# Local attention's first batch normalised and projected inside the last steps of linear attention

## The edit

Batch 0's normalisation, transpose and q, k, v projections leave local attention and become a class `First`, whose parts are called between the last steps of linear attention on each engine. Its buffers, and those of `Route`, which hold its queries and keys, are now allocated for both stages, at the other end of SBUF. ScalarE's steps behind the last batch are written out in a new order (the next-to-last output rows ahead of a router row, the turned rows ahead of the copy to H). The wait for the stored score rows moves from linear attention's end to the load at local attention's start. In local attention the first scores' maxima now stand before batch 1's normalisation on VectorE, the first exponentials before the descent's first step on ScalarE, and TensorE's first scores wait for all borders of the values to be cleared, in four memsets of half the former size.

```diff
     # linear attention, SyncE
-                sp.wait_ge(S["s_stored"], 16 * B)
...
     # linear attention, GpSimd, in step(b)
                     done(b - 1, power, 2)
+                    if b == B - 1:
+                        first.power(pool, 0)
...
     # linear attention, ScalarE
-                for b in range(-3, B + 3):
+                for b in range(-3, B):
                     step(b)
+
+                output_rows(B - 2)
+                router_scores(B - 3)
+                first.turned(act, ps)
+                first.query(act, ps, 0)
+                turned_h2(B - 2)
+                keep(B - 2)
+                first.query(act, ps, 1)
+                output_rows(B - 1)
+                router_scores(B - 2)
+                first.query(act, ps, 2)
+                turned_h2(B - 1)
+                keep(B - 1)
+                first.query(act, ps, 3)
+                router_scores(B - 1)
+                first.value_act(act, ps, 0)
+                first.value_act(act, ps, 1)
...
     # linear attention, TensorE
-                for b in range(-2, B + 2):
+                for b in range(-2, B):
                     step(b)
+
+                pe.wait_ge(m["early_in"], 16 * len(m["early_loads"]))
+                pe.wait_ge(S["q_act"], B)
+                pe.wait_ge(S["v_ready"], B)
+                first.turn(pe, ps)
+                first.project_query(pe, ps, 0)
+                first.project_key(pe, ps, 0)
+                turn_h2(B - 2)
+                first.project_query(pe, ps, 1)
+                route(B - 2)
+                first.project_key(pe, ps, 1)
+                first.project_query(pe, ps, 2)
+                first.project_key(pe, ps, 2)
+                turn_h2(B - 1)
+                first.project_query(pe, ps, 3)
+                route(B - 1)
+                first.project_key(pe, ps, 3)
+                for i in range(TPB):
+                    first.project_value(pe, ps, i)
...
     # linear attention, VectorE
-                for b in range(-4, B + 2):
+                for b in range(-4, B):
                     step(b)
+
+                first.statistics(dve, 0)
+                residual(B - 1)
+                negative_shift(B - 2, 2)
+                first.centre(dve, 0)
+                measure_sum(B - 1)
+                first.key(dve, ps, 0)
+                negative_shift(B - 1, 2)
+                finish(B - 1)
+                for i in range(1, PAIRS):
+                    first.key(dve, ps, i)
+                first.value_dve(dve, ps, 2)
+                first.value_dve(dve, ps, 3)
...
+class First:
+    ORDER = ("xnT", "q0", "k0", "q1", "k1", "q2", "k2", "q3", "k3", "v0", "v1", "v2", "v3")
+    BANKS = (1, 2, 3, 6)
...
+    def bank(self, ps, name):
+        return ps[:, self.BANKS[self.ORDER.index(name) % len(self.BANKS)], :]
+
+    def statistics(self, dve, b):
+        link = Chain(dve, self.S["dve_step"], b * self.LN)
+        layer_norm_stats(dve, link, lambda c: self.m["H"][:, b * TPB + c, :], self.stats, self.mv, self.var[:, :], self.S["var_ready"], self.met[:, :])
+        link.ends_at(self.LN)
+
+    def power(self, pool, b):
+        pool.wait_ge(self.S["var_ready"], b + 1)
+        self.nc.gpsimd.tensor_tensor(self.rstd[:, :], self.var[:, :], self.m["mhalf"][:, 0:TPB], ALU.pow).then_inc(self.S["rstd_ready"], 1)
+
+    def centre(self, dve, b):
+        dve.wait_ge(self.S["rstd_ready"], b + 1)
...
+        layer_norm_apply(dve, lambda c: self.m["H"][:, b * TPB + c, :], lambda c: self.hn[:, c, :], self.mv, self.rstd).then_inc(self.S["hn_ready"], 1)
+
+    def turn(self, pe, ps):
+        pe.wait_ge(self.S["hn_ready"], 1)
+        turn = self.bank(ps, "xnT")
+        for c in range(TPB):
+            ins = self.nc.tensor.transpose(turn[:, c * P:(c + 1) * P], self.hn[:, c, :], self.m["ident"][:, :])
+        ins.then_inc(self.S["xnT_ps"], 1)
+
+    def project_query(self, pe, ps, i):
+        if i == 0:
+            pe.wait_ge(self.S["xnT_ready"], 1)
+        self.free(pe, f"q{i}")
+        self.nc.tensor.matmul(self.bank(ps, f"q{i}"), self.m["w_qkv_l"][:, i * P:(i + 1) * P], self.xnT[:, :], start=True, stop=True).then_inc(self.S["q_ps"], 1)
...
+    def turned(self, act, ps):
+        act.wait_ge(self.m["early_in"], 16 * len(self.m["early_loads"]))
+        act.wait_ge(self.S["xnT_ps"], 1)
+        self.nc.scalar.activation(self.xnT[:, :], self.bank(ps, "xnT"), ACT.Identity, bias=self.m["ln_b"][:, 0:1], scale=self.m["ln_g"][:, 0:1]).then_inc(self.S["xnT_ready"], 1)
+
+    def query(self, act, ps, i):
+        act.wait_ge(self.S["q_ps"], i + 1)
+        self.nc.scalar.activation(self.m["route"].first_qT[:, i, :], self.bank(ps, f"q{i}"), ACT.Copy, scale=float(DH) ** -0.5).then_inc(self.S["q_ready"], 1)
+
+    def key(self, dve, ps, i):
+        dve.wait_ge(self.S["k_ps"], i + 1)
+        dve.tensor_copy(self.m["route"].first_kT[:, i, :], self.bank(ps, f"k{i}")).then_inc(self.S["k_ready"], 1)
...
     # local attention, SyncE
+                sp.wait_ge(S["s_stored"], 16 * B)
                 sp.dma_start(s[:, :], dram["s"].rearrange("b r l -> (b r) l")).then_inc(S["s_in"], 16)
...
     # local attention, ScalarE
-                act.wait_ge(early_in, early_total)
-                for g in range(NG):
-                    take(-1, 1, TURNS[g][0])
+                exps(0, 0, 0)
                 descend(0)
-                exps(0, 0, 0)
                 by_batch(act, step)
...
     # local attention, TensorE
-                pe.wait_ge(early_in, early_total)
-                for g in range(NG):
-                    turns(-1, 1, TURNS[g])
-                pe.wait_ge(S["consts_ready"], 2)
+                pe.wait_ge(S["consts_ready"], 4)
                 pe.wait_ge(S["hidden_ready"], 2)
                 scores_wait(0, 0, 0)
                 scores(0, 0, 0)
...
     # local attention, VectorE
-                for part in range(2):
-                    normalise(0, part)
-
                 all_sims = ps[:, 2:6, :].rearrange("p b (h k) -> p (b h) k", k=KSPAN)
                 dve.memset(all_sims[0:WIN, :, VIS:KSPAN], NEG).then_inc(S["hidden_ready"], 1)
                 dve.memset(all_sims[WIN:P, :, 0:WIN], NEG).then_inc(S["hidden_ready"], 1)
                 hide(0)
                 hide(1)
+                for own in V:
+                    dve.memset(own[0:WIN, 0, :], 0.0).then_inc(S["consts_ready"], 1)
+                    dve.memset(own[WIN:P, VT - 1, :], 0.0).then_inc(S["consts_ready"], 1)
+                maxima(0, 0, 0)
+                for part in range(2):
+                    normalise(1, part)
                 dve.wait_ge(m["layer1_in"], 16 * len(m["layer1_loads"]))
                 dve.wait_ge(S["s_in"], 16)
                 dve.tensor_reduce(smax[:, :], s[:, :], AX.X, ALU.max).then_inc(S["smax_ready"], 1)
...
                 descend(0)
-                for part in range(2):
-                    normalise(1, part)
-
-                dve.memset(V[0:WIN, :, 0, :], 0.0).then_inc(S["consts_ready"], 1)
-                dve.memset(V[WIN:P, :, VT - 1, :], 0.0).then_inc(S["consts_ready"], 1)
-                for slot in TURNS:
-                    for name in slot[1:]:
-                        take(-1, 1, name)
-                maxima(0, 0, 0)
                 by_batch(dve, step)
```

More of the change, by code:

```diff
@@ L94, in attention0_phase @@
 def attention0_phase(nc, ctx, m, dram):
+    m["route"], m["first"] = Route(nc, m), First(nc, m)
     with ExitStack() as scope:
@@ L127, in attention0_phase @@
         h2, h2T = sb("h2", [P, TPB, D]), sb("h2T", [P, L])
-        s_row = sb("s_row", [ROUTES, L])
+        first = m["first"]
+        s_row, s_stored = first.s_row, first.S["s_stored"]
         names = ("c_loaded modh_in mod_in mod1_in x0_in x_in w_in c_exp_ready silu_ready silu0_ready modh_ps mod_ps mod_copied mod_ready mod0_stored mod1_stored bc_first_in bc_in setup_step ones_ready "
@@ L131, in attention0_phase @@
                  "hn_ready hnT_ps hnT_ready q_ps kvin_ps q_act k_act v_ready qf_ready kf_ready kv_ps kv_ready num_ps den_step o_ready oT_ps oT_ready attn_ps attn_read attn_gated x_ready "
-                 "h2_raw h2_scaled h2_ready h2_kept h2T_ps h2T_ready s_ps s_ready s_stored").split()
+                 "h2_raw h2_scaled h2_ready h2_kept h2T_ps h2T_ready s_ps s_ready").split()
         S = {n: nc.alloc_semaphore("a_" + n) for n in names}
@@ L194, in _ @@
                     sp.wait_ge(S["s_ready"], b + 1)
-                    sp.dma_start(dram["s"][b], s_row[:, :]).then_inc(S["s_stored"], 16)
-                sp.wait_ge(S["s_stored"], 16 * B)
+                    sp.dma_start(dram["s"][b], s_row[:, :]).then_inc(s_stored, 16)
             @block.gpsimd
@@ L308, in router_scores @@
                     act.wait_ge(S["s_ps"], b + 1)
-                    since(act, S["s_stored"], b * 16)
+                    since(act, s_stored, b * 16)
                     nc.scalar.copy(s_row[:, :], s_ps).then_inc(S["s_ready"], 1)
@@ L531, in step @@
                     done(b - 2, negative_shift, 2)
```

(83 more changed lines are left out.)

## The computation

```python
# linear attention, with modulation by (shift, scale, gate)
h  = modulate(layer_norm(x), sa, ca)
x  = x + ga * (h + linear_attention(layer_norm(h) * gamma + beta) @ Wout)
h2 = modulate(layer_norm(x), sb, cb)              # kept as H
# router: one row of scores per routing token, then 50 steps of coordinate descent
s  = einsum('bnd,rd->brn', h2, routing_token)
for _ in range(50):
    a = logk - logsumexp(s + b); b = -relu(s + a)
# local attention: windows of 64 tokens that see themselves and both neighbours
xn = layernorm(h2, ln_g, ln_b)
q, k, v = split(xn @ w_qkv, 3)                    # 8 heads of 64
attn = softmax(q * DH ** -0.5 @ around(k))
light = (attn @ around(v)) @ w_out
```

## Where the time went without the edit

| | before |
|---|---|
| median of 3 runs | 1440.58 us (1439.68 to 1442.77) |
| profiled execution | 1444.1 us, span 1442.3 us |
| busy share of the span | PE 87%, DVE 80%, ACT 75%, POOL 61% |
| mean granted TensorE clock | 0.951 |
| linear attention ends, local attention begins | 137.5 us after the span's start |

### One profiled run, no edit

How to read it: one execution, slowest core, us unless ns; L and a number is a source line. 1 busy time by engine, 2 the same in 40 slices (tenths; PEclk the granted TensorE clock), 3 DMA queues, 4 the chain that set the end, 5 groups by cost and what they waited for, 6 DMA issues and landing times. The chain is left out here.

```text
span 1442.3 us, 30103 instructions
## 1 busy us (share of the span) xinstructions
PE 1255.5 (87%) x9769; PEld 918.6 (64%) x9769; DVE 1149.4 (80%) x3478; ACT 1083.4 (75%) x2412; POOL 883.3 (61%) x561
## 2 busy tenths in 40 slices
PE   4784899989999899987999999669989999898997
PEld 1551466656666677764455554548878778787787
DVE  5983677776768499943788787669999999999997
ACT  4783688877866577654787777259999999999996
POOL 2773244333333235452454454269999999999996
PEclk7996899999999999998999999769999999999999
DMA  9001000000010000005322432000000000000000
GB/s 286 2 2 50 25 2 2 2 2 2 1 31 2 31 31 30 2 1 169 89 75 75 118 104 74 1 1 5 5 7 4 5 4 4 5 4 5 4 6 7
DMA packets 32748, 45.88 MB, mean 32 GB/s; under 512 B 4916, under 2 KB 23988, under 8 KB 32248
## 3 DMA queue, kind: packets, MB, share of 16 engines
q1 hardware_dynamic: 31480, 43.98, 10.0%
q10 hardware_dynamic: 1152, 0.41, 0.1%
HBM read 42.04 MB, written 2.34 MB: 31 GB/s over the span
## 5 line engine op out<-in xcount | busy, mean ns | idle before, releaser
L2531 POOL TENSOR_TENSOR e_pair<-e_ex 128x1024 f32<-128x1024 f32 x256 | 479.1, 1909 | 13.1 <-ACT e_ex L2557 13.1
L2777 DVE SCALAR_TENSOR_TENSOR e_share<-e_pair,e_best,e_ps 128x1024 f32<-128x1024 f32 x256 | 321.9, 1269 | 4.1 <-ACT e_ps L2565 3.1
L2565 ACT ACTIVATE e_ps<-e_pair,e_norm 128x1024 f32<-128x1024 f32 x256 | 284.2, 1116 | 29.8 <-DVE e_share L2777 22.8
L842 POOL TENSOR_TENSOR b_prob<-b_prob,b_rec 128x1024 f32<-128x1024 f32 x64 | 121.1, 1893 | 205.5 <-DVE b_rec L1089 205.5
L2674 PE MATMUL e_ps<-ident,e_share 128*128 128x128 f32 x2048 | 244.7, 273 | 0.1
L2674 PEld LDWEIGHTS e_ps<-ident,e_share 128*128 128x128 f32 x2048 | 227.9, 141 | 1.4 <-issue 1.1
L1870 POOL TENSOR_TENSOR d_decay<-d_grow,d_hide 128x512 f32<-128x512 f32 x64 | 86.8, 1376 | 84.9 <-DMA d_grow<-router_scores 84.9
L860 ACT ACTIVATE b_prob<-b_ps,b_nmax 128x256 f32<-128x256 f32 x256 | 117.0, 466 | 7.4 <-DVE b_nmax L1078 7.3
L1078 DVE TENSOR_REDUCE b_nmax<-b_ps 128x4 f32<-128x1024 f32 x64 | 77.3, 1208 | 16.4 <-PE b_ps L1005 16.1
L1910 ACT ACTIVATE d_decay<-d_decay,d_nsum 128x128 f32<-128x128 f32 x256 | 80.2, 389 | 11.4 <-POOL d_decay L1870 10.8
L964 PE MATMUL b_ps<-b_xnT,w_qkv_l_rows 128*128 128x512 f32 x128 | 70.9, 646 | 10.4 <-DVE LT L1118 3.8
(11 more groups left out here) (386 smaller groups left out, 2996.0 us busy)
## 6 DMA issues: line engine op xcount, KB each, us to landing
d_grow<-router_scores SPq DMA_DIRECT2D x32, 512.0 KB, 4.0
r_score<-token_scores SPq DMA_DIRECT2D x8, 512.0 KB, 4.0
d_eT<-router_scores SPq DMA_DIRECT2D x64, 64.0 KB, 4.4
BC<-mod_rows SPq DMA_DIRECT2D x1, 2560.0 KB, 9.3
BC<-mod_rows SPq DMA_DIRECT2D x1, 2304.0 KB, 10.0
X<-in_x SPq DMA_DIRECT2D x8, 256.0 KB, 6.8
out<-e_y SPq DMA_DIRECT2D x32, 64.0 KB, 1.5
e_wq_rows<-in_e_wq SPq DMA_DIRECT2D x1, 1024.0 KB, 6.4
```

The source lines that it names most:

```text
L842: nc.gpsimd.tensor_tensor(prob[:, g % 2, :, :], prob[:, g % 2, :, :], rec[:, g % 2, :].unsqueeze(2).to_broadcast([P, HPG, KSPAN]), ALU.mul ...
L2531: nc.gpsimd.tensor_tensor(pair[:, h % PAIR_SLOTS, :].rearrange("p (i j) -> p i j", j=NKEYS), ex[:, c % 2, 0, h, :].unsqueeze(2).to_broadca ...
L2565: nc.scalar.activation(scaled_ps(h), pair[:, h % PAIR_SLOTS, :], ACT.Copy, scale=norm[:, c % 2, h:h + 1]).then_inc(S["share_ready"], 1)
L2777: dve.scalar_tensor_tensor(out=share[:, h % SHARE_SLOTS, :], in0=pair[:, h % PAIR_SLOTS, :], scalar=best[:, c % 2, h, TOPK - 1:TOPK], in1= ...
```

## Timing with the edit

New time over old: 0.9941, so faster.

The changed kernel takes 1433.85 us (median of 7 runs, 1430.42 to 1434.77) beside 1440.83 us (1437.28 to 1442.77) for the kernel before in the same runs. The ratio is 0.9941, with a 95% interval of 0.9928 to 0.9955. It is faster by 7.0 us of the forecast 11, inside the stated range but near its slow end. The profiled execution has a span of 1433.0 us in place of 1442.3, at a mean granted clock of 0.958 in place of 0.951.

The account below looks back on a forecast made before the run. The prediction took a chain of small dependent steps to bound the stage boundary. A first update some 11.5 us earlier, less about 0.5 us for a low-clock TensorE, gave 11 us: 1429.5 us, range 1425.5 to 1435.0.

Parts of the forecast that it names:

- the first update: Local attention's coordinate descent: first update about 13.5 us after the stage's start, near 150.5 us, some 11.5 us earlier.
- the second batch's normalisation: Local attention's opening, VectorE: stays after the first maxima, ahead of the first update, priced at 3.7 us from batch 0's.
- a chain of small dependent steps: Linear attention's tail and local attention's opening: small dependent steps set the time, no engine's throughput; the other engines wait.
- the size of the moved projections: Linear attention's tail: thirteen projections and a transpose, mostly fitting into waits; ten projections read as 7.36 us at low clock.
- What runs past the old end: End of linear attention's tail: keys and values behind the last router product probably overrun by 1 to 3 us.
- the start of local attention: Boundary between the two stages: local attention was expected to start near 137 us, much as before the change.
- the memsets: Local attention before its first scores: four of score banks and four of value borders remain, about 4 us.
- The store of the last score row: Stage boundary: local attention no longer starts behind this store, which gives about 2 us back.
- The half microsecond given back to a cold TensorE: Entry to the descent loop: about 0.5 us lost because TensorE enters it at the low clock.
- The rival: Linear attention's tail: moved matmuls delay the last batch, tail grows 14.5 us, time about 1444 us; chance of slower 0.03.

## Review

### Why the direction was right and the size was not

**The main cause.** The kernel is faster because local attention's opening no longer normalises, transposes and projects batch 0 while everything else waits. From the stage's start to the first update of the coordinate descent, from which the loop runs on, it took 24.68 us before and takes 13.61 us now. Without the moved work, with ScalarE's new order alone, that stretch stayed at 24.68 us and the kernel took 1439.40 us beside 1441.12 us (95% interval of the ratio 0.9968 to 1.0000). Of the 11.07 us, 4.96 us are lost again ahead of the stage, where linear attention's tail, from its last quotients to local attention's start, grew from 25.31 to 30.27 us. The gain lies ahead of the first scores, which follow the stage's start after 4.39 us in place of 20.43. Behind them the way to the first update grew from 4.25 to 9.22 us: the second batch's normalisation and the descent's opening, which ran beside the projections before, now follow the first maxima. No run took the opening's new order, or the moved wait for the stored score rows, apart from the rest.

**What bounded the place.** The prediction said that a chain of small dependent steps set the time of the tail, and not any engine's throughput. That was so of the tail before: TensorE busy 5.09 of 14 us, from 124 to 138 us, at a granted clock of 0.50. It was not so of the opening, of which the prediction said the same: while the moved projections ran there, from 143.40 to 157.93 us, TensorE was busy 13.91 of 14.53 us.

```profile
143.40:157.93 14.53, 13.91 (x27) 5.21 (x27) 8.82 (x27) 4.94 (x10) 1.01 (x1) 0.81 0.21 83
```

Nor did it carry over to the changed kernel, where TensorE is busy 13.82 us from 124 to 138 us and has 0.18 us without work between 123.02 us and its last projection. Its timeline in the changed kernel, from the first key projection on:

```profile
124.89 1.92 PE L801 MATMUL a_ps<-b_xnT,w_qkv_l_rows 128*128 128x512 f32 x2
126.59 1.00 PE L365 MATMUL a_ps<-ident,a_h 128*128 128x128 f32 x4
127.43 1.02 PE L797 MATMUL a_ps<-b_xnT,w_qkv_l_rows 128*128 128x512 f32 x2
128.38 1.02 PE L419 MATMUL a_ps<-a_h2T,a_rt 128*2 128x512 f32 x2
129.33 1.12 PE L801 MATMUL a_ps<-b_xnT,w_qkv_l_rows 128*128 128x512 f32 x2
130.29 1.02 PE L797 MATMUL a_ps<-b_xnT,w_qkv_l_rows 128*128 128x512 f32 x2
131.15 1.02 PE L801 MATMUL a_ps<-b_xnT,w_qkv_l_rows 128*128 128x512 f32 x2
132.35 0.63 PE L365 MATMUL a_ps<-ident,a_h 128*128 128x128 f32 x4 [0.18 <-DVE a_h L548]
...
136.79 2.84 PE L810 MATMUL a_ps<-w_qkv_l_rows,b_xnT 128*128 128x512 f32 x6
```

**The step that failed: the size of the moved projections.** The prediction took a row "x10, 7.36 us" of the opening before for ten projections at the low clock, and let most of the thirteen that were moved vanish in the waits. The count is of instructions, and each matmul of these is two ("x2" behind each single projection above), so the row was five matmuls, 1.47 us each on average, at a mean granted clock of 0.62. At a granted clock of 0.50, the low level, one took 1.7 to 1.9 us in the changed kernel (the key at 124.89 us, until the next work at 126.59), at 1.00 it took 0.86 to 1.05. The thirteen matmuls kept TensorE for some 13 us (3.57 for the first two, about 5.8 for the other six queries and keys, 3.85 for the values), more than the 8.9 us that it had idle from 124 to 138 us before. What runs past the old end was forecast as 1 to 3 us; the tail's last copy ended at 140.36 us where it had ended at 134.81, 5.55 us later. So the start of local attention, forecast near 137 us, came at 141.65 us, and these 4.65 us are the missing gain. With the four value projections put back into the opening, the stage started 4.07 us earlier, counted from the last quotients, and the kernel took 1429.61 us.

**What the prediction did not see: who works beside the moved work.** The centring of batch 0 took 1.11 us before and 4.11 us in its new place, beside GpSimd's residual products, and TensorE waited 3.5 us for it. With the centring put ahead of the residual, two calls earlier and into a gap of GpSimd, it took 1.11 us, the stage began 2.91 us earlier, counted from the last quotients, and the kernel took 1429.59 us. All thirteen matmuls were still in the tail there, so their size alone does not make up the 4.65 us: 2.91 us of it hung on the stretch. Both this and the values' 4.07 us are won in the same run of TensorE's work, and no run made both changes, so the two are not to be added. The Trainium skill, page "SBUF — State Buffer", section "Who interferes with whom", states that VectorE's tensor_scalar can enter a mode that takes the port pair it shares with GpSimd, and that the later one then waits for the other's whole instruction. The trace agrees: 342 ns for the centring instruction that came first, and up to 1419 ns, one 1.26 us product of GpSimd and a little more, for those that did not.

**What was right, and the small terms.** Not all of the 20.43 us from the stage's start to the first scores was to be won, since memsets, the second batch's normalisation and the descent's opening remain: the first update was forecast 13.5 us behind the stage's start and came 13.61 us behind it. Of this the memsets (4 us forecast, 4.39 measured to the first scores) and the second batch's normalisation (3.7, and 3.73 from 148.80 to 152.53 us) had been priced from rows; the other 5.8 us, 5.49 measured, had no row behind them, so that the close match is in part luck. The store of the last score row no longer holds the stage: from its copy's end to the next stage it was 2.69 us (134.81 to 137.50), and now only 1.29 us pass from the last copy's end (140.36) to 141.65; that is 1.4 us and not the 2 us forecast, if all of it is the store's. The half microsecond given back to a cold TensorE at the loop's entry did not come: the lead over the kernel before is 6.92 us at the first update and 6.88 us at the fourth. The new order of ScalarE's tail, for which the prediction had no term, is worth 2.01 us of tail in the trace without the moved work and 0.86 us with it; the times give no closer figure.

**The rival.** By the strongest way to the other side the moved matmuls would have delayed the last batch step by step, and the tail would have grown by 14.5 us. It grew by 4.96 us. TensorE's clock helped: once the projections kept it at work, the granted clock of the window from 124 to 138 us was 0.88 in place of 0.50, and a projection fell from 1.9 us (0.50, until 126.59 us) to 0.9 us (1.00, from 127.43 us on).

### What to carry to other kernels

Before work is moved into the gaps of a latency chain, price it per call and not per counted instruction, and set the sum against the idle time of the engine that has to do it; when the sum is larger, as here with some 13 us beside 8.9, that engine becomes the bound and the rest lengthens the stage. Move the part that the next stage needs last (here the values) into a gap that lies behind the boundary. Look also at what the other engines do at the new place: two calls earlier, the same four instructions cost about a quarter.

### What was not expected of the hardware

A VectorE instruction that waits for GpSimd looks busy in the trace. Four tensor_scalar instructions of 128x128 took 4.11 us beside back-to-back GpSimd products of 1.26 us and 1.11 us alone. One instruction alone shows it too: with the centring put earlier, the small tensor_scalar that ends batch 7's statistics took 1.23 us beside such a product, and 0.17 us in the changed kernel, where GpSimd was just done with its product.

```profile
122.89 1.26 POOL L219 TENSOR_TENSOR a_h<-a_h,BC 128x512 f32<-128x512 f32 x1
122.95 1.23 DVE L79 TENSOR_SCALAR a_var<-a_mv 128x4 f32<-128x4 f32 x1
```

The two rows are of the kernel with the centring ahead of the residual.
